# First chunk: one weight unit's sums of each stage made by GpSimd instead of VectorE

## What was changed

Of the units of each stage from the second on, the last one (15 units in all) has its sums made by GpSimd, at steps 7 or 5 of the stage before. VectorE makes the first unit of a gate and up stage at step 8 (before: the two at steps 6 and 10), and the first two of a down stage at 6 and 11, or 4 and 9 (before: three at 6, 10, 12, or 4, 8, 10). Who waits for a unit's sums waits on the semaphore of the engine that makes them.

```diff
@@ -52,17 +52,17 @@
     STAGE += [[_ph * 18 + 2 * _j, _ph * 18 + 2 * _j + 1] for _j in range(6)]
     STAGE += [[_ph * 18 + 12 + 3 * _r + _i for _i in range(3)] for _r in range(2)]
 
-SUMS = {}
+SUMS, SUMG = {}, {}
 for _q in range(1, len(STAGE)):
     _us, _round, _after = STAGE[_q], _q % 8 >= 6, (_q - 1) % 8 >= 6
     if _round and not _after:
-        SUMS[_q - 1, 6], SUMS[_q - 1, 10], SUMS[_q - 1, 12] = _us
+        SUMS[_q - 1, 6], SUMS[_q - 1, 11], SUMG[_q - 1, 7] = _us
     elif _round:
-        SUMS[_q - 1, 4], SUMS[_q - 1, 8], SUMS[_q - 1, 10] = _us
-    elif _q == 9:
-        SUMS[_q - 1, 6], SUMS[_q - 1, 11] = _us
+        SUMS[_q - 1, 4], SUMS[_q - 1, 9], SUMG[_q - 1, 5] = _us
     else:
-        SUMS[_q - 1, 6], SUMS[_q - 1, 10] = _us
+        SUMS[_q - 1, 8], SUMG[_q - 1, 7] = _us
+BY_G = [1] + sorted(SUMG.values())
+BY_V = [0] + sorted(SUMS.values())
 U_GU = lambda ph, j, kd: ph * 18 + 2 * j + kd
 U_DN = lambda ph, k: ph * 18 + 12 + k
 
@@ -284,10 +284,10 @@
 
         def un_done(e, U):
 
-            if U == 1:
-                e.wait_ge(g_un, 1)
+            if U in BY_G:
+                e.wait_ge(g_un, BY_G.index(U) + 1)
             else:
-                e.wait_ge(v_un, max(U, 1))
+                e.wait_ge(v_un, BY_V.index(U) + 1)
 
         def unit_a(e, U, step):
 
@@ -492,7 +492,8 @@
                             if m == 0:
                                 e.wait_ge(d_u[U % NUB], 16 * (U // NUB + 1))
                         if m == 2:
-                            un_done(e, U_DN(ph, kts[-1]))
+                            for kt in kts:
+                                un_done(e, U_DN(ph, kt))
                     else:
                         w = ((c - 1) * 2 + ph) * 7 + m
                         e.wait_ge(d_wd[w % 2], 16 * (w // 2 + 1))
@@ -1327,6 +1328,10 @@
             def ve_settle():
                 e.wait_ge(g_ve, ve[0])
 
+            def unit(U):
+                unit_a(e, U, ve_step)
+                unit_b(e, U, ve_step, ve_settle, g_un)
+
             def rstd(done, at, sd, mv, s0, s1, out_count):
 
                 rs(done, at, sd, mv, s0, s1).then_inc(out_count, 1)
@@ -1411,6 +1416,8 @@
                                     lo(b - 1, bs[j - 1][1], bs[j - 1][2], p)
                             if k == 5:
                                 lo(b, J, u, 1)
+                            if c == 0 and (ph * 8 + j, k) in SUMG:
+                                unit(SUMG[ph * 8 + j, k])
                             if k == 11:
                                 lo(b, J, u, 4)
                             if k == 12:
@@ -1441,6 +1448,8 @@
                             if c == 0 and ph == 0 and n < NCH and i in (4, 8):
 
                                 load_x(1, 2 * j + (i - 4) // 4)
+                            if c == 0 and (ph * 8 + 6 + j, i) in SUMG:
+                                unit(SUMG[ph * 8 + 6 + j, i])
                             ds = d_slot(c, j, i)
                             if n < NCH and ds is not None:
                                 if ph == 1 and 4 <= ds < 12:
```

## The program it belongs to

```
# x: 8 x 4096 x 1024; DS = 64; HIDDEN = 3072
q, k, v = x Wq^T + bq, x Wk^T + bk, x Wv^T + bv
S_t = sigmoid(decay) * S_(t-1) + v_t k_t^T;  o_t = S_t q_t      # scan over t
x = layernorm(x + (x + o Wo^T + bo))
gate, up = x (w_gate/127)^T, x (w_up/127)^T                      # integer weights, -127..127
h = silu(gate) * up
x = layernorm(x + h (w_down/127)^T)
```

## Where the time went without the edit

| | us |
|---|---|
| median of 3 runs | 1978.54 |
| lowest and highest | 1976.82, 1978.74 |
| profiled execution, its span (slowest core) | 1977.5 |
| spans of the 8 cores | 1969.5 to 1977.5 |
| busy in the span: PE, DVE, ACT, POOL | 1932.0, 1134.5, 632.4, 486.6 |

### One profiled run, no edit

The page is one execution under the profiler, slowest core; times in us unless marked ns, Lnnn a source line. Parts: engine busy times, 40 slices in busy tenths (PEclk is TensorE's granted clock), DMA queues, the critical chain, the costliest instruction groups (busy, mean ns, idle before and its releaser), DMA issues.

```text
span 1977.5 us, 42073 instructions; the slowest of 8 cores (1969.5 to 1977.5 us)
## 1 busy us (share of the span) xinstructions
PE 1932.0 (98%) x14923; PEld 1447.1 (73%) x14923; DVE 1134.5 (57%) x1950; ACT 632.4 (32%) x1206; POOL 486.6 (25%) x520
## 2 busy tenths in 40 slices
PE   7899899999999999999999999999999999999998
PEld 4785666958779586886859768596786958778684
DVE  6877886545555465553655546655555545555245
ACT  4441333313333133331333213332233313333132
POOL 4541335301143013320143101431014301141010
PEclk9999999999999999999999999999999999999999
DMA  8699985844438354473536635375353744437333
GB/s 195 160 229 220 216 210 187 263 133 151 154 124 282 112 171 139 146 258 109 180 115 203 214 122 175 114 233 189 113 176 125 245 149 131 165 124 218 126 125 123
DMA packets 114195, 337.38 MB, mean 171 GB/s; under 512 B 10211, under 2 KB 42468, under 8 KB 113990
## 3 DMA queue, kind: packets, MB, share of 16 engines
q1 hardware_dynamic: 92038, 269.52, 42.8%
q0 software_dynamic: 13888, 50.47, 10.9%
q10 hardware_dynamic: 8064, 14.68, 2.5%
HBM read 303.70 MB, written 49.81 MB: 179 GB/s over the span
## 4 chain that ended last, share of the span: by engine, by line
PE 91%; DVE 3%; DMA 2%; issue 2%; POOL 1%; ACT 1%; SPq 0%; DVEq 0%; ACTq 0%; POOLq 0%
PE pb L476 56%; PE pb L522 29%; DMA wreg<-wguT 2%; PE pb L424 1%; PE pb L334 1%; PE pb L335 1%; PE pb L336 1%; PE pb L407 1%; PE pb L408 1%; DMA ws<-xT 1%; DVE xt L1102 0%; PE pb L352 0%; DVE ws L1063 0%; PE pb L370 0%; PE pb L359 0%
## 5 line engine op out<-in xcount | busy, mean ns | idle before, releaser
L476 PE MATMUL pb<-x1H,wreg 128*128 128x256 f16 x5376 | 1182.7, 273 | 16.6 <-ACT ws L712 7.3
L476 PE MATMUL pb<-x1L,wreg 128*128 128x256 bf16 x5376 | 1182.7, 273 | 0.0
L476 PEld LDWEIGHTS pb<-x1H,wreg 128*128 128x128 f16 x5376 | 526.2, 98 | 87.5 <-issue 22.2
L476 PEld LDWEIGHTS pb<-x1L,wreg 128*128 128x128 f16 x5376 | 525.5, 98 | 66.4 <-issue 0.2
L522 PE MATMUL pb<-wreg,hH 128*128 128x512 f16 x1344 | 511.2, 380 | 5.9 <-DVE xt L1102 5.3
L522 PE MATMUL pb<-wreg,hL 128*128 128x512 f16 x1344 | 511.0, 380 | 0.0
L1371 POOL TENSOR_TENSOR hL<-ws,hH 128x512 bf16<-128x512 f32 (+1 forms) x207 | 202.4, 988 | 983.0 <-ACT hH L728 983.0
L1102 DVE SCALAR_TENSOR_TENSOR xt<-pb,xt 128x512 f32<-128x512 f32 x252 | 171.5, 689 | 252.2 <-PE pb L522 251.6
L728 ACT CAST hH<-ws 128x512 f16<-128x512 f32 (+1 forms) x375 | 202.5, 573 | 268.5 <-DVE ws L1074 182.5
L522 PEld LDWEIGHTS pb<-wreg,hH 128*128 128x128 f16 x1344 | 131.6, 98 | 165.4 <-issue 14.9
L522 PEld LDWEIGHTS pb<-wreg,hL 128*128 128x128 bf16 x1344 | 131.4, 98 | 151.6 <-issue 1.1
(11 more groups left out here) (184 smaller groups left out, 1475.0 us busy)
## 6 DMA issues: line engine op xcount, KB each, us to landing
wreg<-wgu_s SPq DMA_DIRECT2D x294, 512.0 KB, 4.0
wreg<-wdn_s SPq DMA_DIRECT2D x98, 768.0 KB, 4.3
xt<-x POOLq DMA_DIRECT2D x32, 512.0 KB, 6.9
wgu_s<-wreg SPq DMA_DIRECT2D x24, 640.0 KB, 10.3
xs<-xT ACTq DMA_DIRECT2D x56, 256.0 KB, 6.0
out<-xt POOLq DMA_DIRECT2D x28, 512.0 KB, 7.0
wreg<-wguT POOLq DMA_DIRECT2D x24, 512.0 KB, 12.0
wdn_s<-wreg SPq DMA_DIRECT2D x12, 640.0 KB, 5.9
```

The costliest lines, as they stand in the source:

```text
L476: ins = e.matmul(bank[:, uu * 256:(uu + 1) * 256], wreg[:, wb[uu] + ku * 128:wb[uu] + ku * 128 + 128], xsrc[:, off:off + 256], start=(OPEN ...
```

## Timing with the edit

Change in run time: +0.41%.

The kernel with the change took 1986.31 us (median), against 1978.54 us before: 1.0041 times as long, with a 95% interval of 1.0029 to 1.0054. It is slower, by some 8 us. The ratios in this document leave disturbed runs out, so they are not the quotients of the medians beside them. The profiled execution has a span of 1987.9 us (slowest core 4; the cores take 1977.7 to 1987.9).

A forecast was written before the change was run, and what follows sets the result against it. TensorE sets the time over the whole run, with short first-chunk waits for PSUM service; 1978.5 - 5.4 (waits back) + 1 (late low halves and loads) = 1974.1 us, 80% between 1967 and 1981.

The forecast's parts named there:

- the change acts only in the first chunk: At 60 to 330 us, where TensorE waits 16.3 us for PSUM service; 14 to 16 us could come back, later chunks unchanged.
- VectorE's relief brings 5.4 us: First chunk: a third of TensorE's 16.3 us of waits for the PSUM service of ScalarE and VectorE comes back.
- VectorE would be relieved of 25 us: First chunk: 15 of 34 units leave VectorE, each four operations at a median of 0.42 us, 1.7 us a unit.
- late low halves and loads cost about 1 us: First chunk: GpSimd's low halves and loads come later and take about 1 us of the gain again.
- GpSimd was half idle on the average: First chunk: GpSimd, busy 11.7 to 15.4 of 30 us, has room for 4.6 us a unit, 69 us in all.
- The way named as the strongest to the other side: First chunk: 76 VectorE sums each lose 0.7 us beside GpSimd's, 53 us, a quarter of 28 on TensorE's path; slower: 0.16.
- The two outliers of before: VectorE f16 sums of 1.375 and 3.645 us instead of 0.42 before the change, read as possibly held up by GpSimd.

## Review

### Why the prediction was wrong

The prediction was 1974.1 us, faster by 4.4; the kernel took 1986.3 us, slower by 0.41% (0.29 to 0.54%). The main cause: GpSimd's sums, once executed, cost more than VectorE's relief is worth, in two about equal parts. With GpSimd's part of the sums cut to 16 of 512 columns (narrow sums), so all but left out, the kernel took 0.9949 of the time before, and its first chunk (from the first matmul of its first stage to the first of the second chunk, mean of the cores in one trace each) 256.6 us instead of 266.7: that is the relief, 10.1 us. With GpSimd kept busy as long as in the change, but by memsets, which only write SBUF, the first chunk took 264.4 us: 7.8 us are given back by GpSimd's longer work alone, without added reads of SBUF. With the real sums it took 274.2 us: 9.8 us more, which comes with their reads of SBUF beside VectorE's. -10.1 + 7.8 + 9.8 = +7.5 us, the loss in the traces. The timed ratios, 0.9949, 0.9999 and 1.0041, give 9.9 and 8.3 us for the two parts; an interval of such a ratio is 2.5 to 3.5 us to either side, so "about equal" is as much as can be said.

Point by point:

- That the change acts only in the first chunk, where TensorE waits for PSUM work: right. Behind the first chunk both kernels take 1656 to 1657 us.
- That VectorE's relief brings 5.4 us (a third of 16.3 us of waits): right in direction, and about half of what it is worth, 10.1 us. The listed waits for VectorE were not the whole: with narrow sums the waits for ScalarE's PSUM service fell from 8.4 to 3.3 us on the mean of the cores, all gaps of TensorE at 60 to 330 us from 20.7 to 12.6 us, and the time missing by the lower granted clock from 2.8 to 1.7 us.
- That VectorE would be relieved of 25 us: the step that failed. The sum priced what stays on VectorE at its old duration. With narrow sums the 25 us did come: VectorE was busy for 1109.1 us instead of 1133.6, mean of the cores. With the real sums it was busy for 1133.5 us, and nothing of the relief was left. The mean sum rose from 0.542 us (136 before) to 0.793 us (76 left), so VectorE spent 60.3 us on its sums instead of 73.7, 13.4 us less and not 25. Its f32 operations of two SBUF sources rose from 0.471 to 0.566 us, 7.5 us in all. That second rise does not come from the new sums' reads alone: with memsets, too, these operations took 0.552 us, and 0.75 us where they fell beside GpSimd's low halves of h, which read SBUF and come later than before.
- That late low halves and loads cost about 1 us: the other step that failed, and the larger miss in its ratio. With memsets in place of the sums it is 7.8 us, most of it in one stage: the second half's first down stage (14) went from 21.7 us with narrow sums to 26.9 with memsets, where TensorE waited for GpSimd's low halves, 3.7 us in one wait (core 5; 3.4 us on the mean of the cores). That GpSimd was half idle on the average hid it: GpSimd works in program order, the last unit's weights land late, and the low halves queue behind a 5.3 us unit. In the change itself TensorE's waits for low halves are only 1.0 us on the mean of the cores, and those for VectorE are the longer ones: the 7.8 us are what length costs when nothing else is added, and that they add up with the 9.8 us in just this way is argued from the four kernels, not seen in one.
- The way named as the strongest to the other side, VectorE's sums held up beside GpSimd's, at 1985.5 us and with a chance of 0.16 for slower: this mechanism is real, and the time it gave was near, but for mixed reasons. It supposed 53 us of delay on 76 sums; measured are 19 us on them (76 times 0.251) and 7.5 on the f32 operations. The rest of the loss came from GpSimd's longer work. So the nearness of 1985.5 to the measured 1986.3 us is luck. The two outliers of before (1.375 and 3.645 us) were worth more weight: in the trace of before the sums with no GpSimd operation beside them took 0.42 us, and those beside GpSimd's low halves of h 0.73 us on the mean.

What shows the collision, as the mean duration of a VectorE f16 sum by the GpSimd instruction that it overlaps most, all cores: none 0.42 us; memset 0.42 (31 sums a core); copy of 780 columns 0.83; copy of 1088 columns 1.07; GpSimd's own sum of 512 columns 1.09 (27 sums a core, in the change). VectorE's 128x256 f32 operations with one PSUM source stay at 0.42 us in every kernel. The Trainium skill, page "SBUF — State Buffer", section "Who interferes with whom", states this rule: a VectorE instruction with two SBUF inputs contends with a GpSimd instruction that reads SBUF, and not with one that only writes. The traces here agree, by 0.42 us beside memsets and 1.09 us beside sums. One operation with a single tensor from SBUF was slowed as well, the tensor_scalar on xt of 128x1024 f32: 0.81 us alone, and 1.24 us beside the sums of the change.

Making GpSimd begin a unit only when VectorE had done its own did not help (1.0047, 1.0031 to 1.0064): the sums were fast again, but the f32 operations of VectorE rose to 0.783 us, and two of them to 1.16 and 1.08 us, since GpSimd's unit reads SBUF for 5 us of each stage wherever it is put, and VectorE has operations of two SBUF sources nearly everywhere. The waits of GpSimd for weights (33 us) are not a cause by themselves: with narrow sums they are the same, and the kernel is the fastest. VectorE's new steps do not make the loss as a whole either, by the same run, but they have a part in stages 7 and 8 (counted from 0): with narrow sums these take 34.2 us, as with memsets, against 31.8 before and 38.5 with the change. So of the 6.7 us lost there 2.4 are there without GpSimd's work; whether by the steps or by the late weights was not tested. With three of the fifteen stages undone (the units made in stages 7, 8 and 13) the loss fell to 0.12%. In stage 7 the trace of the change (core 4) shows where its time goes: the weights land late, both engines start on them together at 181.1 us, VectorE takes 5.3 us for a unit, and TensorE waits 4.23 us for the PSUM work behind it.

What stays open: the 9.8 us are the distance between memsets and real sums of the same total length. Copies of that length, which read SBUF too, gave only 4.2 us, with a slowing of VectorE's sums to 0.83 instead of 1.09 us. That the shorter delay explains the whole difference is possible, but was not shown; the timed ratios of memsets and copies (0.9982 to 1.0015 and 1.0008 to 1.0029) overlap a little. Those of memsets and of the change (1.0029 to 1.0054) do not.

### What to carry to other kernels

Before work of two SBUF inputs moves from VectorE to GpSimd, sort VectorE's operations in the trace by what GpSimd does beside them: if those beside a GpSimd read are slower, then price both the moved work and all that stays near it at the slow duration. Price the receiving engine by its order, not by its idle share: what stands behind the new 5 us in its program, and which engine waits for that. Here a wait between the two engines only moved the collision. What stayed at its duration beside GpSimd's sums was VectorE's work with one operand from PSUM (0.42 us throughout), so the sums would have to lie beside that; no run here tried it.

### What the runs showed of the hardware

- A GpSimd memset of 128x916 f16 took 0.86 us, and VectorE's sums and f32 operations of two SBUF sources kept their 0.42 us beside it. A GpSimd copy of 128x780 f16 took 0.84 us, and beside it VectorE's sums took 0.83 us. A memset of 128x1536 took 1.38 us.
- Memsets are not free for all of VectorE: its tensor_scalar of 128x1024 f32 (one tensor from SBUF) took 0.81 us alone and beside memsets of 916 columns, but 1.16 us on seven of eight cores beside memsets of 1088 columns (on core 0 that memset ran on 0.61 us into it, the one of 916 columns 0.18 us).
- Two chains that collide fall into step: at 181 to 186 us of core 4 each of VectorE's four f16 sums, 0.42 us alone, took 1.19 to 1.41 us and ended 0.3 us behind the GpSimd sum beside it. The profile counts that time as busy, not as a wait. GpSimd's own sums went from 1.15 to 1.33 us at the median on two of their lines.
- Behind a wait of 4.2 us the granted clock was at 1.2 of 2.4 GHz for 3.4 us, and TensorE's 128x512 matmuls took 0.63 us instead of 0.38, so this wait cost more than its length: in the first chunk the time missing by the clock was 6.3 us with the change, and 2.8 us before.
